# Low part behind the joined maxima, two side scores ahead of a pair's first scores, and the value products of block columns 4 to 7 in one group behind the turn

## The chip, the cores and the metric

The kernel runs on one core of one Trainium2 chip. The metric is device time in microseconds (us), the median of three runs; lower is better.

## The reference, cut to what matters

A layer norm, a differential attention over 8 heads, and a mixture of experts, added up. The change touches the attention alone. For each of the 4 x 8 pairs of batch and head there are two softmaxes over 1024 causal positions, on two halves of the head's channels; their difference is applied to the values:

```python
x = L0_attn_x                                   # (4, 1024, 256)
xn = _layernorm(x, axis=-1)
x = x + _L0_attn_ref(xn, ...) + _L0_ffn_ref(xn, ...)

# _L0_attn_ref
scores = jnp.einsum('bhqd,bhkd->bhqk', q, k) / math.sqrt(dh)
attn = jax.nn.softmax((scores + causal[None, None]).astype(jnp.float32), axis=-1)
attn = attn[:, :nh] - attn[:, nh:] * lmbda
out = jnp.einsum('bhqk,bhkd->bhqd', attn, v)
o = (o32 * jax.lax.rsqrt(jnp.mean(o32 * o32, axis=-1, keepdims=True) + EPS))
```

## The kernel before, in words

The program has four parts one after the other: projections of the tokens and routing, the attention, and the experts' feed-forward. The attention is a software pipeline written out by hand, one order for each engine, with semaphores between them. It goes through 32 pairs n (batch and head); `step(n)` is one pair's turn of it, a loop body holds three steps, and the two softmaxes of a pair are its halves h = 0, 1. The 1024 positions are 8 blocks of 128, and a "block column" c is one block of keys against all queries from c*128 on.

In step n, TensorE (PE) does five kinds of work:

- `score(n, c, h)`, line 831: the transposed scores of block column c into `ps_s[h]`, the negated row maxima being an extra row of the operand `stack`. ScalarE (ACT) takes their exponentials into `probs` (line 919), and GpSimd (POOL) cuts the diagonal block (line 719).
- `value(n, c)`, line 847: values times exponentials into `ps_o`, after the cut. Each call is a row of instruction pairs, one for either half.
- `side(n + 1, m)`, line 807: the scores of the next pair in the other orientation, in 24 parts (m = 0 to 23) of 128 to 512 columns, in the two banks of `ps_x` in turn. VectorE (DVE) takes each part's row maximum (lines 969 and 972). A part can't be written before the maximum of the part two before it is out.
- `turn_max(n + 1)`, line 814: a transposition of the joined maxima `row_max` (DVE line 976, `join_maxima`). DVE negates the result into `max_row` (line 981, `negate_max`), and a DMA of SyncE's (SP) queue, line 615, places it in `stack`, where the next step's first score waits for it (`max_placed`). Side part 1 of the next step overwrites the turned maxima, so it waits for `max_turned`.
- `project(n + 3, half, part)`, line 790: query and key projections of the pair three ahead, in four parts, behind the scores of block columns 4 to 7, into the first bank of `ps_s[0]` (half 0) and `ps_s[1]` (half 1). ACT rounds each half to `qk_hi` (line 912), DVE keeps the remainder `qk_lo` (line 958, `low_part`). The next step's first scores write `ps_s` again and wait for these remainders (`lo_out`). The stack of the pair is built from them by 12 DMAs (line 610).

At the start of a step PE also turns the previous pair's result (`turn_out`, line 855), once DVE has copied `ps_o` to `o_raw` (line 987, `copy_out`), which waits for the last value product of the pair.

Two tables set PE's order. `SIDE[c]` says how many side parts stand before the two scores of block column c, how many behind them, and how many behind the projection. `VALUES[c]` says which value products end block column c. DVE goes through the 24 maxima in order, with the first remainder, `low_part(n + 3, 0)`, behind the maximum of part 19 (`LOW_AT` is 20), and ends with join, negation, second remainder and copy.

The profile of before has the line numbers given here. The changed file is one line shorter at the top, so its lines are one lower: 830 for 831.

Of the kernel before, what the change touches and what calls it, by code (L numbers as in the profile page):

```python
# [22 lines left out]
QB = S // P  # L23
# [26 lines left out]
NPART = len(PARTS)  # L50


SIDE = {0: (0, 2, 1), 1: (0, 1, 0), 2: (2, 2, 0), 3: (2, 2, 0), 4: (2, 0, 2), 5: (2, 0, 2), 6: (2, 0, 2)}
VALUES = {1: (0,), 2: (1,), 3: (2,), 4: (3,), 6: (4, 5), 7: (6, 7)}
PROJECT = {4: (0, 0), 5: (0, 1), 6: (1, 0), 7: (1, 1)}
LOW_AT = NPART - 4
NB = 3


def wait(eng, sem, count):  # L60

    if not isinstance(count, int) or count > 0:
        eng.wait_ge(sem, count)
# [447 lines left out]
def attention(nc, ctx, wqk, pair_weights, xT, xT_dram, v_all, ident, lam_sum, o_dram,  # L511
# [50 lines left out]
    def projection(n, half):  # L562

        if isinstance(n, int) and n < NB:
            return (ps_x, ps_s[0], ps_s[1])[n][:, half * GRP:(half + 1) * GRP]
        return ps_s[half][:, 0:GRP]
# [214 lines left out]
    def _(pe):  # L781
        def project(n, half, chunks=range(DC)):

            pe.wait_ge(w_split, n + 1)
            if chunks[0] == 0 and n >= NB:

                pe.wait_ge(exped, NSTEP * (n - NB) + 2 * (QB // 2 - 1) + half + 1)
            for c in chunks:
                for i, (w, xt) in enumerate(((w_hi, xT_hi), (w_lo, xT_hi), (w_hi, xT_lo))):
                    last = nc.tensor.matmul(projection(n, half), w[:, c, :],  # L790
                                            xt[:, c, bass.ds((n // NH) * S + half * GRP, GRP)],
                                            start=(c == 0 and i == 0), stop=(c == DC - 1 and i == 2))
            if chunks[-1] == DC - 1:
                last.then_inc(projected, 1)

        def side(n, p, m):

            h, i, k0, k1 = PARTS[m]
            if m == 0:
                pe.wait_ge(stacked, 192 * (n + 1))  # L800
            if m == 1:

                wait(pe, max_turned, n)
            before = had_bank(n, m)
            if before >= 0:
                pe.wait_ge(side_max, NPART * n + before + 1)
            last = nc.tensor.matmul(part_bank(n, m)[:, 0:k1 - k0], stack[0:STK, p, Q[h], i * P:(i + 1) * P],  # L807
                                    stack[0:STK, p, K[h], k0:k1], start=True, stop=True)
            last.then_inc(side_scores, 1)

        def turn_max(n, p):

            pe.wait_ge(max_joined, n + 1)
            nc.tensor.transpose(ps_x[0:2 * QB, GRP:GRP + P], row_max[:, p, :], ident[:]).then_inc(max_in_psum, 1)

        def score(n, p, c, h):

            s = 2 * c + h
            if s == 0:
                pe.wait_ge(max_placed, 16 * (n + 1))  # L820
            if s < 2 and isinstance(n, int) and n == 0:
                pe.wait_ge(lo_out, 2 * (s + 2))
            elif s < 2 and not (isinstance(n, int) and n + 2 >= NPAIR):
                pe.wait_ge(lo_out, 2 * (n + 2) + s + 1)
            if not (isinstance(n, int) and n == 0 and s < 2):
                pe.wait_ge(exped, NSTEP * n + s - 1)
            ps = ps_s[h]
            q0 = c * P
            while q0 < S:
                q1 = min((q0 // GRP + 1) * GRP, S)  # L830
                last = nc.tensor.matmul(ps[:, q0:q1], stack[0:STK + 1, p, K[h], c * P:(c + 1) * P],  # L831
                                        stack[0:STK + 1, p, Q[h], q0:q1], start=True, stop=True)
                q0 = q1
            last.then_inc(scored, 1)
# [17 lines left out]
        def turn_out(n):  # L852
            pe.wait_ge(o_copied, n + 1)
            for i in range(QB):
                last = nc.tensor.transpose(ps_o[:, i * P:(i + 1) * P], o_raw[:, i * P:(i + 1) * P], ident[:])
            last.then_inc(o_turned, 1)

        def step(n, p, sides=True, projects=True, turns=True):
            parts = iter(range(NPART) if sides else ())

            def some(count):
                for _, m in zip(range(count), parts):
                    side(n + 1, (p + 1) % NB, m)

            for c in range(QB):
                before, behind, last = SIDE.get(c, (0, 0, 0))
                some(before)
                score(n, p, c, 0)
                score(n, p, c, 1)
                some(behind)  # L870
                if c == 0 and turns:
                    turn_out(n - 1)
                if c in PROJECT and projects:
                    half, part = PROJECT[c]
                    project(n + 3, half, range(part * DC // 2, (part + 1) * DC // 2))
                some(last)
                for v in VALUES.get(c, ()):
                    value(n, p, v)
                if c == 6 and sides:
                    turn_max(n + 1, (p + 1) % NB)  # L880

        for n in range(NB):
            project(n, 0)
# [9 lines left out]
        n = TRIPS * NB + 1  # L893
# [60 lines left out]
    def _(dve):  # L954
        def low_part(n, half):
            cols = slice(half * GRP, (half + 1) * GRP)
            dve.wait_ge(hi_out, 2 * n + half + 1)
            nc.vector.tensor_tensor(qk_lo[:, cols], projection(n, half), qk_hi[:, cols].bitcast(F32), ALU.subtract  # L958
                                    ).then_inc(lo_out, 1)
# [14 lines left out]
        def join_maxima(n, p):  # L974
            dve.wait_ge(side_max, NPART * (n + 1))
            nc.vector.tensor_reduce(row_max[:, p, :], part_max[:, p], AX_X, ALU.max).then_inc(max_joined, 1)

        def negate_max(n):
            dve.wait_ge(max_in_psum, n + 1)
            wait(dve, max_placed, 16 * n)  # L980
            nc.vector.tensor_scalar(max_row[:], ps_x[0:2 * QB, GRP:GRP + P], -1.0, None, ALU.mult
                                    ).then_inc(max_turned, 1)
# [20 lines left out]
        def step(n, p, sides=True, projects=True, turns=True):  # L1003

            for m in range(NPART if sides else 0):
                side_maxima(n + 1, (p + 1) % NB, m)
                if m == 1 and turns:
                    combine(n - 1)
                if m == LOW_AT - 1 and projects:
                    low_part(n + 3, 0)  # L1010
            if sides:
                join_maxima(n + 1, (p + 1) % NB)
                negate_max(n + 1)
            elif turns:
                combine(n - 1)
            if projects:
                low_part(n + 3, 1)
            copy_out(n)
# [25 lines left out]
        n = TRIPS * NB + 1  # L1044
# [561 lines left out]
```

## Time and profile before

| | us |
|---|---|
| median of 3 runs | 1370.1 (1369.67 to 1370.65) |
| the profiled execution | 1371.85 |
| its span, first to last instruction | 1370.1 |
| TensorE (PE) busy in the span | 1210.9 (88%) |
| VectorE (DVE) busy | 866.9 (63%) |
| ScalarE (ACT) busy | 608.3 (44%) |
| GpSimd (POOL) busy | 488.8 (36%) |

Attention steps stand from 123.7 us (the first turn of maxima) to 927.7 us. "Busy" counts an engine as busy from an instruction's start to its modelled end; matmuls overlap, so the distance between two starts tells more of PE than the durations. In the rows below the number in brackets at a row's end is the engine's idle time before the row and what ended it.

### The profile page before, as it was taken

To read this page: it belongs to the slowest core of one execution; us is meant where nothing else is said; L and a number is where in the kernel's file an instruction comes from. 1 tells how busy PE (TensorE), PEld (TensorE's weight loads), DVE (VectorE), ACT (ScalarE), POOL (GpSimd) and SP (SyncE) were. 2 spreads that over 40 slices of the span, in tenths; PEclk is the share of its full clock that TensorE was granted. 3 is DMA by queue.
4 is the path that set the end of the run, shared out by engine and by line. 5 is a ranking of instruction groups with operands and counts; after the bars stand their busy time and mean duration, and the time that the engine had idled before them with its cause. 6 is when DMAs were issued, how large, how long until landed. Compare 5 with 4: busy or idle time off the path is not lost. (4 is left out here: it accounts for less than half of the span.)

```text
span 1370.1 us, 22552 instructions
## 1 busy us (share of the span) xinstructions
PE 1210.9 (88%) x6756; PEld 829.6 (61%) x6756; DVE 866.9 (63%) x2312; ACT 608.3 (44%) x1061; POOL 488.8 (36%) x929
## 2 busy tenths in 40 slices
PE   5527999999999999999999999982998999999985
PEld 4514555555555555555555555442898999888874
DVE  7675666666666666666666666635555555488786
ACT  3204444444444444444444444444666666544431
POOL 0011344444344344443443543430000000377775
PEclk9857999999999999999999999995999999999998
DMA  5406335345344354353453443574455555356763
GB/s 171 149 13 168 101 97 148 91 112 138 86 122 125 86 141 107 97 144 92 115 133 86 130 117 82 141 211 163 155 170 169 170 179 177 106 173 219 249 202 104
DMA packets 155780, 186.34 MB, mean 136 GB/s; under 512 B 50192, under 2 KB 115216, under 8 KB 154640
## 3 DMA queue, kind: packets, MB, share of 16 engines
q1 hardware_dynamic: 142608, 149.24, 39.2%
q0 software_dynamic: 13056, 35.67, 8.1%
q8 instruction: 59, 0.97, 0.3%
q14 instruction: 57, 0.47, 0.1%
HBM read 73.43 MB, written 60.82 MB: 98 GB/s over the span
## 5 line engine op out<-in xcount | busy, mean ns | idle before, releaser
L919 ACT ACTIVATE probs<-ps_s 128x512 f32<-128x512 f32 (+7 forms) x512 | 305.4, 648 | 441.0 <-PE ps_s L831 440.9
L847 PE MATMUL ps_o<-probs,v_ones 128*64 128x512 f32 (+3 forms) x1536 | 292.5, 501 | 2.5 <-POOL probs L719 1.3
L719 POOL TENSOR_SCALAR_AFFINE_SELECT probs<-probs 128x128 f32<-128x128 f32 x512 | 146.7, 294 | 393.4 <-ACT probs L919 388.9
L969 DVE CUSTOM_DVE_ANT_0 masked_part<-ps_x,mask 128x128 bf16<-128x128 f32 x504 | 235.9, 484 | 68.1 <-PE ps_x L807 67.9
L807 PE MATMUL ps_x<-stack 96*128 96x128 f32 x756 | 251.8, 396 | 25.7 <-DVE part_max L972 21.9
L972 DVE TENSOR_REDUCE part_max<-ps_x 128x1 f32<-128x512 f32 x252 | 173.9, 690 | 133.2 <-PE ps_x L807 125.8
L807 PEld LDWEIGHTS ps_x<-stack 96*128 96x128 f32 x756 | 133.5, 190 | 195.0 <-DVE part_max L969 101.2
L1190 POOL DMA_INDIRECT picked<-slot_results,rows x128 | 132.4, 1034 | 299.3 <-DMA slot_results<-ys 255.5
L831 PE MATMUL ps_s<-stack 97*128 97x512 f32 (+3 forms) x768 | 195.0, 362 | 18.1 <-DMA stack<-max_row 15.3
L847 PEld LDWEIGHTS ps_o<-probs,v_ones 128*64 128x64 f32 x1536 | 93.7, 136 | 113.9 <-issue 79.2
L831 PEld LDWEIGHTS ps_s<-stack 97*128 97x128 f32 x768 | 125.6, 191 | 45.7 <-DMA stack<-max_row 22.8
L742 POOL DMA_INDIRECT slot_tokens<-token,token_rows x128 | 126.5, 988 | 47.7 <-issue 44.3
L1535 PE MATMUL ps_h<-we_hi,xs_hi 128*128 x288 | 91.1, 316 | 14.7 <-issue 14.7
L790 PE MATMUL ps_s<-xT,wq_hi 128*128 128x512 f32 x248 | 98.7, 402 | 3.2 <-POOL wq_lo L725 3.2
L1466 PE MATMUL ps_h<-xg,we_hi 128*128 128x512 f32 x256 | 87.4, 403 | 0.0
L1535 PE MATMUL ps_h<-w_lo_all,xs_hi 128*128 x288 | 82.5, 287 | 0.0
L1535 PE MATMUL ps_h<-we_hi,xs_lo 128*128 x288 | 81.8, 284 | 0.0
L1391 DVE TENSOR_TENSOR gT_lo<-ps_c,gT_hi 128x256 fp32r<-128x256 f32 x72 | 30.5, 424 | 67.4 <-ACT gT_hi L1257 67.3
L958 DVE TENSOR_TENSOR qk_lo<-ps_s,qk_hi 128x512 fp32r<-128x512 f32 x62 | 42.5, 688 | 47.7 <-ACT qk_hi L912 47.7
L1535 PEld LDWEIGHTS ps_h<-we_hi,xs_hi 128*128 128x128 f32 x288 | 55.4, 192 | 24.9 <-issue 22.8
L1370 DVE SCALAR_TENSOR_TENSOR res<-picked,gate,res 128x256 f32<-128x256 f32 x128 | 52.0, 477 | 11.6 <-DMA picked<-slot_results,rows 11.6
L1263 ACT ACTIVATE ys<-ps_y 128x512 f32<-128x512 f32 x72 | 43.0, 597 | 31.0 <-PE ps_y L1555 31.0
(186 smaller groups left out, 1947.6 us busy)
## 6 DMA issues: line engine op xcount, KB each, us to landing
stack<-qk_hi SPq DMA_DIRECT2D x256, 128.0 KB
xs<-slot_tokens SPq DMA_DIRECT2D x72, 256.0 KB, 2.9
slot_results<-ys SPq DMA_DIRECT2D x72, 256.0 KB, 2.0
stack<-qk_lo SPq DMA_DIRECT2D x128, 128.0 KB
tokens_turned<-xT SPq DMA_DIRECT2D x32, 256.0 KB, 3.5
xg<-tokens_turned SPq DMA_DIRECT2D x8, 1024.0 KB, 8.0
x_in<-in_L_attn_x SPq DMA_DIRECT2D x8, 512.0 KB, 4.2
wq_raw<-in_L_attn_wqk SPq DMA_DIRECT2D x32, 128.0 KB, 3.2
```

Of the source, the lines that this page charges most:

```text
L719: pool.affine_select(out=probs[:, at, q0:q0 + P], in_=probs[:, at, q0:q0 + P], compare_op=ALU.is_ge, fill=0.0, base=0, pattern=[[1, P]], c ...
L742: pool.indirect_dma_start(out=slots, out_offset=bass.IndirectOffsetOnAxis(ap=token_rows[:, p, k:k + 1].bitcast(U32), axis=0), in_=token[:, ...
L790: last = nc.tensor.matmul(projection(n, half), w[:, c, :], xt[:, c, bass.ds((n // NH) * S + half * GRP, GRP)], start=(c == 0 and i == 0), ...
L807: last = nc.tensor.matmul(part_bank(n, m)[:, 0:k1 - k0], stack[0:STK, p, Q[h], i * P:(i + 1) * P], stack[0:STK, p, K[h], k0:k1], start=Tru ...
L831: last = nc.tensor.matmul(ps[:, q0:q1], stack[0:STK + 1, p, K[h], c * P:(c + 1) * P], stack[0:STK + 1, p, Q[h], q0:q1], start=True, stop=True)
L847: last = nc.tensor.matmul(ps_o[h * 64:(h + 1) * 64, q0:q1], v_ones[:, p, c, :], probs[:, at, first:first + q1 - q0], start=(c == 0), stop= ...
L919: nc.scalar.activation(probs[:, at, q0:q1], ps_s[h][:, c * P:S], ACT.Exp, scale=SCALE).then_inc(exped, 1)
L969: nc.vector.tensor_tensor_reduce(masked_part[:, m % 4, 0:width], part, mask[:, GRP - width:GRP], 1.0, -3e38, ALU.add, ALU.max, out).then_i ...
L972: nc.vector.tensor_reduce(out, part, AX_X, ALU.max).then_inc(side_max, 1)
L1190: pool.indirect_dma_start(out=picked[:, u % 2, j, k], out_offset=None, in_=slot_out, in_offset=bass.IndirectOffsetOnAxis(ap=rows[:, at:at ...
L1466: last = nc.tensor.matmul(ps_h[e % 2][:, i, :], w[:, E + e, at:at + H], xg[:, g % 2, a, c, :], start=(k == 1), stop=(k == 3 * DC))
L1535: last = nc.tensor.matmul(ps_hs(i)[:, j], a[:, i % 2, j, c], w[:, mine, span].rearrange("p e n -> p (e n)"), start=(k == 1), stop=(k == 3 ...
```

## The change

Three edits of the attention's order, none of which adds or removes an instruction:

1. PE: side parts 0 and 1 of a step move from behind the two scores of block column 0 to before them.
2. PE: the value products of block columns 4 and 5 leave block column 6 and join those of 6 and 7 at the pair's end. `turn_max` moves from behind block column 6 to behind the scores and the projection of block column 7, ahead of the four value products.
3. DVE: `low_part(n + 3, 0)` moves from behind the maximum of part 19 to between the join and the negation.

```diff
-SIDE = {0: (0, 2, 1), 1: (0, 1, 0), 2: (2, 2, 0), 3: (2, 2, 0), 4: (2, 0, 2), 5: (2, 0, 2), 6: (2, 0, 2)}
-VALUES = {1: (0,), 2: (1,), 3: (2,), 4: (3,), 6: (4, 5), 7: (6, 7)}
+SIDE = {0: (2, 0, 1), 1: (0, 1, 0), 2: (2, 2, 0), 3: (2, 2, 0), 4: (2, 0, 2), 5: (2, 0, 2), 6: (2, 0, 2)}
+VALUES = {1: (0,), 2: (1,), 3: (2,), 4: (3,), 7: (4, 5, 6, 7)}
 PROJECT = {4: (0, 0), 5: (0, 1), 6: (1, 0), 7: (1, 1)}
-LOW_AT = NPART - 4
@@ TensorE, step
                 some(last)
+                if c == QB - 1 and sides:
+                    turn_max(n + 1, (p + 1) % NB)
                 for v in VALUES.get(c, ()):
                     value(n, p, v)
-                if c == 6 and sides:
-                    turn_max(n + 1, (p + 1) % NB)
@@ VectorE, step
                 if m == 1 and turns:
                     combine(n - 1)
-                if m == LOW_AT - 1 and projects:
-                    low_part(n + 3, 0)
             if sides:
                 join_maxima(n + 1, (p + 1) % NB)
+                if projects:
+                    low_part(n + 3, 0)
                 negate_max(n + 1)
```

TensorE's queue in the kernel before, from side parts 22 and 23 (`ps_x`, 512 columns) over the end of a pair to the next pair's first scores (`ps_s`, waiting for `max_placed`); `ps_o<-probs` are value products:

```order
L807 MATMUL ps_x<-stack 128x512 [waits side_max] x2
L847 MATMUL ps_o<-probs,v_ones 64x512 [waits cut]
L847 MATMUL ps_o<-probs,v_ones 64x384 [waits cut]
L814 MATMUL ps_x<-ident,row_max 16x128 [waits max_joined]
L831 MATMUL ps_s<-stack 128x128 [waits exped] x2
L790 MATMUL ps_s<-xT,wq_hi 128x512 [waits w_split]
L847 MATMUL ps_o<-probs,v_ones 64x256 [waits cut]
L847 MATMUL ps_o<-probs,v_ones 64x128 [waits cut]
L831 MATMUL ps_s<-stack 128x512 [waits exped,lo_out,max_placed]
L807 MATMUL ps_x<-stack 128x128 [waits stacked]
L807 MATMUL ps_x<-stack 128x256 [waits max_turned]
L855 MATMUL ps_o<-ident,o_raw 128x128 [waits o_copied]
```

The same place of TensorE's queue in the changed kernel (rows that only repeat a kind are left out of both):

```order
L806 MATMUL ps_x<-stack 128x512 [waits side_max] x2
L830 MATMUL ps_s<-stack 128x128 [waits exped] x2
L789 MATMUL ps_s<-xT,wq_hi 128x512 [waits w_split]
L813 MATMUL ps_x<-ident,row_max 16x128 [waits max_joined]
L846 MATMUL ps_o<-probs,v_ones 64x512 [waits cut]
L846 MATMUL ps_o<-probs,v_ones 64x384 [waits cut]
L846 MATMUL ps_o<-probs,v_ones 64x256 [waits cut]
L846 MATMUL ps_o<-probs,v_ones 64x128 [waits cut]
L806 MATMUL ps_x<-stack 128x128 [waits stacked]
L806 MATMUL ps_x<-stack 128x256 [waits max_turned]
L830 MATMUL ps_s<-stack 128x512 [waits exped,lo_out,max_placed]
L854 MATMUL ps_o<-ident,o_raw 128x128 [waits o_copied]
```

All four value products now stand between the turn and the next pair's first scores, and so do the two small side parts; between side parts 22 and 23 and the turn only two short scores and a projection are left.

VectorE's queue in the kernel before, from the maximum of part 19 (256 columns) to the copy of the result:

```order
L969 ISA masked_part,part_max<-ps_x,mask 128x256 [waits side_scores]
L958 TENSOR_TENSOR qk_lo<-ps_s,qk_hi 128x512 [waits hi_out]
L972 TENSOR_REDUCE part_max<-ps_x 128x1 [waits side_scores]
L969 ISA masked_part,part_max<-ps_x,mask 128x384 [waits side_scores]
L972 TENSOR_REDUCE part_max<-ps_x 128x1 [waits side_scores]
L969 ISA masked_part,part_max<-ps_x,mask 128x512 [waits side_scores]
L976 TENSOR_REDUCE row_max<-part_max 128x16 [waits side_max]
L981 TENSOR_SCALAR max_row<-ps_x 16x128 [waits max_placed,max_in_psum]
L958 TENSOR_TENSOR qk_lo<-ps_s,qk_hi 128x512 [waits hi_out]
L987 COPY o_raw<-ps_o 128x1024 [waits o_turned,pv_done]
```

VectorE's queue at the same place in the changed kernel:

```order
L968 ISA masked_part,part_max<-ps_x,mask 128x256 [waits side_scores]
L971 TENSOR_REDUCE part_max<-ps_x 128x1 [waits side_scores]
L968 ISA masked_part,part_max<-ps_x,mask 128x384 [waits side_scores]
L971 TENSOR_REDUCE part_max<-ps_x 128x1 [waits side_scores]
L968 ISA masked_part,part_max<-ps_x,mask 128x512 [waits side_scores]
L975 TENSOR_REDUCE row_max<-part_max 128x16 [waits side_max]
L957 TENSOR_TENSOR qk_lo<-ps_s,qk_hi 128x512 [waits hi_out]
L980 TENSOR_SCALAR max_row<-ps_x 16x128 [waits max_placed,max_in_psum]
L957 TENSOR_TENSOR qk_lo<-ps_s,qk_hi 128x512 [waits hi_out]
L986 COPY o_raw<-ps_o 128x1024 [waits o_turned,pv_done]
```

The first remainder has gone from ahead of the maxima of parts 20 to 23 to ahead of the negation. ScalarE's, GpSimd's and SyncE's queues are the same in both kernels.

## Rows read from the trace of the kernel before

**Rows 1.** Busy time by stage: stretch, length, then engines, PE's granted clock, DMA.
```profile
135.00:480.00 345.00, 328.82 (x1607) 185.17 (x1606) 224.52 (x674) 150.43 (x261) 149.13 (x334) 1.00 0.43 111
480.00:880.00 400.00, 380.95 (x1849) 213.96 (x1849) 260.52 (x781) 174.60 (x299) 173.88 (x389) 1.00 0.44 113
927.00:953.00 26.00, 2.97 (x16) 2.34 (x15) 16.33 (x22) 14.09 (x19) 1.08 (x2) 0.52 0.56 189
```
**Rows 2.** Waits of PE, 135 to 855 us: total, times, longest.
```profile
PE ps_x L807 <- DVE part_max L972: 19.4, 29, 0.7
PE ps_s L831 <- DMA stack<-max_row: 13.0, 28, 0.9
```
**Rows 3.** Timeline of PE, one period: start, length, instruction, idle before.
```profile
502.55 0.28 PE L814 MATMUL ps_x<-ident,row_max 128*16 128x128 f32 x1
...
504.99 1.20 PE L831 MATMUL ps_s<-stack 97*128 97x512 f32 x4 [0.44 <-DMA stack<-max_row]
506.03 0.39 PE L807 MATMUL ps_x<-stack 96*128 96x128 f32 x2
506.29 1.09 PE L855 MATMUL ps_o<-ident,o_raw 128*128 128x128 f32 x8
507.14 0.42 PE L807 MATMUL ps_x<-stack 96*128 96x384 f32 x1
507.40 1.03 PE L831 MATMUL ps_s<-stack 97*128 97x384 f32 x4
508.27 0.39 PE L807 MATMUL ps_x<-stack 96*128 96x512 f32 x1
508.70 1.94 PE L847 MATMUL ps_o<-probs,v_ones 128*64 128x512 f32 x8
...
523.56 0.78 PE L807 MATMUL ps_x<-stack 96*128 96x512 f32 x2 [0.67 <-DVE part_max L972]
...
525.13 0.94 PE L807 MATMUL ps_x<-stack 96*128 96x512 f32 x2
526.00 1.72 PE L847 MATMUL ps_o<-probs,v_ones 128*64 128x512 f32 x8
527.66 0.28 PE L814 MATMUL ps_x<-ident,row_max 128*16 128x128 f32 x1
527.69 0.42 PE L831 MATMUL ps_s<-stack 97*128 97x128 f32 x2
...
528.78 0.87 PE L847 MATMUL ps_o<-probs,v_ones 128*64 128x256 f32 x8
530.11 1.20 PE L831 MATMUL ps_s<-stack 97*128 97x512 f32 x4 [0.45 <-DMA stack<-max_row]
```
**Rows 4.** Timeline of PE, the stretch 525.62 to 525.99: side part 23 alone.
```profile
525.58 0.50 PE L807 MATMUL ps_x<-stack 96*128 96x512 f32 x1
```
**Rows 5.** Timeline of DVE, end of the same pair.
```profile
523.77 0.68 DVE L958 TENSOR_TENSOR qk_lo<-ps_s,qk_hi 128x512 fp32r<-128x512 f32 x1
524.37 0.68 DVE L972 TENSOR_REDUCE part_max<-ps_x 128x1 f32<-128x512 f32 x1
...
525.64 0.69 DVE L972 TENSOR_REDUCE part_max<-ps_x 128x1 f32<-128x512 f32 x1
...
527.00 0.19 DVE L976 TENSOR_REDUCE row_max<-part_max 128x16 f32<-128x32 f32 x1
527.97 0.28 DVE L981 TENSOR_SCALAR max_row<-ps_x 16x128 fp32r<-16x128 f32 x1 [0.79 <-PE ps_x L814]
...
530.13 1.22 DVE L987 COPY o_raw<-ps_o 128x1024 f32<-128x1024 f32 x1
```
**Rows 6.** Timeline of ACT from 507 us: the exponential of half 1, column 0.
```profile
506.68 1.02 ACT L919 ACTIVATE probs<-ps_s 128x1024 f32<-128x1024 f32 x1
```
**Rows 7.** The first turn, where PE waits for the join: DVE, then PE.
```profile
123.46 0.19 DVE L976 TENSOR_REDUCE row_max<-part_max 128x16 f32<-128x32 f32 x1
...
123.70 0.38 PE L814 MATMUL ps_x<-ident,row_max 128*16 128x128 f32 x1 [1.63 <-DVE row_max L976]
```

## The prediction

> **What bounds the kernel now.** I read four views in this order. The stage table first: from 135 to 880 us PE is busy for 95% of the time at a granted clock of 1.00, and no other engine for more than 66% [rows 1]. So PE's order is what counts there, and only its idle time can be won. The waits of PE second: in the attention it waits for two things, each once in a pair: a side part for a row maximum (19.4 us over 29 times, 0.67 us each) and the first score for the placed maxima (13.0 us over 28 times, 0.46 us each) [rows 2]. PE's timeline third: from one turn of the maxima to the next (502.55 to 527.66) a step takes 25.11 us, and the pieces recur at the same distances, 504.99 and 530.11 for the first score [rows 3]. A gain of a tenth of a microsecond in a step is then a gain of 3 us in all. DVE's timeline last: at the end of a pair the maxima of parts 20 to 23, the join, the turn, the negation, the DMA and the first score are a chain that PE waits for [rows 5].
>
> I take the pair that ends at 530 us as the pattern, and side part 22 at 525.13 us as the fixed point, since what stands before it doesn't move: the 0.67 us wait at 523.56 is that of part 20 for part 18's maximum [rows 3], and the remainder stood behind part 19's, later than that. I expect that wait to stay. From 525.13 to the next pair's first value product, whose kind stood at 508.70, one period on 533.81, a step now takes 8.68 us. I work out the same distance for the changed order.
>
> **Edit 3, the remainder behind the join.** It occupied DVE from 523.77 to 524.37, 0.60 us from start to start [rows 5]. The maximum of part 20 can start when the part is out of PE, about 0.5 us behind its start at 523.56, so at 524.1 instead of 524.37. Part 21's maximum then ends 0.26 us sooner, and side part 23, which waited for it, starts about 0.2 us sooner than 525.58 [rows 4]. But part 22's maximum starts at 525.64, when part 22 is out of PE, and 23's stands behind it; both stay, so the join still starts at 527.00 and ends at 527.19 [rows 5]. The price: the remainder now stands between join and negation, so the negation starts at 527.19 + 0.60 = 527.79 at the earliest, and ends at 528.07.
>
> **Edit 2, the turn and the value products.** Before, the turn stood at 527.66, 0.47 us behind the join's end, because value products 4 and 5 held PE. Where PE has waited for a join, the turn came 0.05 us behind its end (123.46 + 0.19 = 123.65, turn at 123.70) [rows 7]. Now PE has only part 23, two short scores and a projection in front of it: scores and projection took 527.69 to 528.78, 1.09 us, so PE is ready at about 526.6. It waits some 0.7 us, a new idle time, and turns at 527.24, which is 0.42 us sooner than now.
>
> From the turn to the first score two paths run side by side:
>
> - The maxima: negation done at 528.07. Before, it was done at 527.97 + 0.28 = 528.25 and the score came at 530.11, 1.86 us later [rows 3, 5]. So the placed maxima allow the score at 528.07 + 1.86 = 529.93.
> - PE: into the value products, 0.10 us (the score behind a turn came 0.03 us later, and the step from part 3 at 508.27 to the value product at 508.70 was 0.43 us where 512 columns go by in 0.23, thus 0.20 for the change of kind; I take the middle) [rows 3]. Products 4 and 5: 526.00 to 527.66, 1.66 us, less 0.10 for leaving the kind, 1.56. Products 6 and 7: 0.87 us from first start to last end, of which 0.17 is the tail of the last one, 0.70. Leaving the kind and the first small part slowed by it: 0.21. The two side parts: 506.03 to 506.29, of which 0.08 us was a wait for the copy, 0.18. The sum is 2.75, so PE is at the score at 529.99.
>
> The later one decides: 529.99 against 530.11 now, 0.12 us won. The wait for the placed maxima falls from 0.45 us to nothing. The join of two groups of value products into one pays part of that: in before, PE changed kind six times in a step and now five.
>
> The change of kind is the one cost that no row shows in its new place. Behind a turn it lies between 0.03 and 0.43 us (the whole step from part 3 to value product, nothing taken off) [rows 3]; I take 0.10, being nearest to the score that follows the turn. At 0.43 the score would be at 530.32.
>
> **Edit 1, the small parts before the first scores.** They cover PE while it would wait for the maxima, and no longer stand behind the scores. Behind the score comes the turn of the result: value products end at 527.24 + 0.10 + 1.56 + 0.87 = 529.77, the copy takes 1.22 us plus 0.10 for the two semaphores, so the turn of the result can start at 531.09. PE is there at 529.99 + 1.04 = 531.03 (504.99 to 506.03) [rows 3, 5]. Not a loss. Then the second pair of scores: before, PE came to score (1, 1) 2.82 us behind the first score (507.40 with 0.18 and 0.23 us for its first two instructions, 507.81). Now it could be there in about 2.64 us, but this score overwrites what the exponential of half 1 reads, and that one ended at 506.68 + 1.02 = 507.70, 2.71 us behind the first score [rows 6]; with the semaphore, 2.76. So of the 0.18 us that the parts leave only 0.06 is won: the value product comes 3.65 us behind the first score instead of 3.71. The cut of the diagonal stays ahead of it: 507.70 plus two semaphores and its 0.3 us is 508.2, against 508.70.
>
> **The sum.** 529.99 + 3.65 = 533.64 against 533.81: 0.17 us a step. The turn stands in 31 steps, which makes 5.3 us. Two of these steps have no projection, which lengthens the new wait but leaves its end at the join; I count them the same. All of it is on the path: the experts' part starts when the attention's block ends, and its PE is idle for most of the stretch from 927 to 953 us with DVE busy for 16.33 of the 26 us [rows 1], after the last step, so that stretch moves as a whole. The span becomes 1370.1 - 5.3 = 1364.8. The profiled execution took 1371.85 us with this span, 1.75 us above the median of the runs; the saving is the same for both, so the predicted median is 1370.1 - 5.3 = 1364.8 us.
>
> A rule that speaks against the change: the granted clock is 1.00 from 135 to 880 us, the 2.4 GHz level, through two idle times of 0.67 and 0.45 us in every step, and 0.52 on the mean of 927 to 953 us, where PE worked for 2.97 us of 26 [rows 1]. In the changed order the idle times are 0.67 and about 0.7 us, 3.7 us apart. The Trainium skill (TensorE: Matmul & The Clock Gate, "A second HAM failure mode: psum-queue depth-cycling") says that frequent short idle times between groups of matmuls can make the clock swing between its levels. The trace so far does not bear it out at 1.1 us of idle time a step; should it happen with 1.4 us, it is the last rival below.
>
> **The rivals.**
>
> - No change. The block of value products ends 0.08 to 0.26 us later than I take. Then the first score stands at 530.07 to 530.25, the value product at 533.72 to 533.90, against 533.81: within 0.09 us a step, 1370 us. For it: each change from part to value product shows 0.20 us. Against it: PE's weights for the value product can be there, since PE waits at the turn.
> - Larger gain. PE comes to the value products right behind the turn (0.03 us) and leaves them without the 0.21: the score is then bound by the maxima, 529.93, and if part 20 to 22 also move up with a freer DVE, the join comes up to 0.26 us sooner (what part 20's maximum gains). That is 0.06 + 0.26 more, 0.4 to 0.5 us a step, some 14 us, 1356. Half of it gives 1360.5. Against it: part 22 starts behind the projection, which does not move.
> - Slower. The value products stand behind a turn that waits, in the same queue, so PE idles 0.7 us with finished exponentials on hand, and everything behind pays if the block is longer than I take. All its costs at their upper ends are 0.43 + 1.66 + 0.87 + 0.39 = 3.35 us from turn to score, the score at 530.59, the value product at 534.24: 0.43 us lost, 13 us in all. It decides from a value block 0.17 us longer than mine on; at 0.10 us beyond that a step loses 0.1 us, 1373 us. For it: 0.7 us of idle time is more than the 0.45 that goes. Against it: the pieces of the block are measured.
> - The clock falls to its 1.2 GHz level around the turn: PE's 5 us of work there take twice as long, 5 us a step, 1500 us and more.
>
> **The numbers.** About 0.2% (2.7 us) is what a measurement of this kernel can tell from no change, 0.09 us a step. Forecast, 0.10 to 0.25 us a step, 0.57; no change 0.22; larger gain 0.11; slower 0.09; clock 0.01. Of the larger gain all, and of the forecast nearly all (0.56), is faster by over 0.2%: 0.67. Within: 0.23. Slower: 0.10. The range is 1359.5 (0.34 us a step) to 1371.5, where half of the slower case begins to count.
>
> **What will show it.** In the page, PE's busy time falls a little (fewer changes of kind) or stays. In the timeline the turn stands 0.05 us behind the join's end with 0.6 to 0.9 us of idle time before it; in PE's waits `row_max` appears with about 20 us over 28 times, `stack<-max_row` shrinks to under 3 us, `part_max` stays near 19. From turn to score 2.70 to 2.80 us (2.45 before), from score to value product 3.65 (3.71), step 24.94 us (25.11). The forecast is wrong if the turn is not 2.11 us behind side part 22, if the first value product stands more than 0.25 us behind the turn, or if the first score waits for the placed maxima by more than 0.1 us.

## The result, and the profile after

| | before | changed |
|---|---|---|
| median of 19 runs (us) | 1372.18 | 1365.31 |
| ratio of the changed kernel to before | | 0.9948 (0.9937 to 0.9960) |
| span of the profiled execution (us) | 1370.1 | 1363.9 |
| PE busy in it (us) | 1210.9 | 1208.5 |

The change makes the kernel 0.5% faster. The 19 runs of each were made beside each other; the runs of before shown ahead of the prediction were three of them. The forecast was 5.3 us less; the ratio says 7.1 us of 1372, the two spans 6.2 us.

The stage table of the changed kernel (stretch, length, busy time of PE, its weight loads, DVE, ACT, POOL, PE's granted clock, DMA share, GB/s), to be held against [rows 1]:

```profile
480.00:880.00 400.00, 381.92 (x1867) 215.33 (x1869) 260.07 (x787) 176.45 (x303) 175.55 (x393) 0.99 0.44 116
922.00:948.00 26.00, 3.05 (x13) 2.66 (x14) 16.19 (x22) 14.09 (x19) 0.72 (x1) 0.52 0.47 158
```

The same 400 us hold more of PE's work (1867 matmuls instead of 1849), and the stretch behind the attention has the same content, 5 us sooner. PE's waits from 135 to 855 us, to be held against [rows 2]:

```profile
PE ps_x L806 <- DVE part_max L971: 19.4, 29, 0.7
PE ps_x L813 <- DVE row_max L975: 11.5, 29, 0.4
```

The wait for the placed maxima has gone, the wait for the maximum of part 18 has stayed to the tenth, and the turn now waits for the join, 0.40 us each time.

PE's timeline of the changed kernel from side part 22 (521.96) to the next pair's first value product (530.33), to be held against [rows 3]:

```profile
521.96 0.69 PE L806 MATMUL ps_x<-stack 96*128 96x512 f32 x2
522.50 0.34 PE L830 MATMUL ps_s<-stack 97*128 97x128 f32 x2
...
523.98 0.28 PE L813 MATMUL ps_x<-ident,row_max 128*16 128x128 f32 x1 [0.40 <-DVE row_max L975]
524.18 2.38 PE L846 MATMUL ps_o<-probs,v_ones 128*64 128x512 f32 x16
526.49 0.50 PE L806 MATMUL ps_x<-stack 96*128 96x128 f32 x2
526.82 1.10 PE L830 MATMUL ps_s<-stack 97*128 97x512 f32 x4
527.88 1.09 PE L854 MATMUL ps_o<-ident,o_raw 128*128 128x128 f32 x8
528.73 0.42 PE L806 MATMUL ps_x<-stack 96*128 96x384 f32 x1
528.99 1.17 PE L830 MATMUL ps_s<-stack 97*128 97x384 f32 x4
530.00 0.40 PE L806 MATMUL ps_x<-stack 96*128 96x512 f32 x1
530.33 1.08 PE L846 MATMUL ps_o<-probs,v_ones 128*64 128x512 f32 x4
```

Turn, one block of 16 value instructions, two small parts, first scores: that is the new order. From part 22 to the value product it is 8.37 us; before it was 8.68. DVE in the same place, against [rows 5]:

```profile
522.40 0.69 DVE L971 TENSOR_REDUCE part_max<-ps_x 128x1 f32<-128x512 f32 x1 [0.30 <-PE ps_x L806]
...
523.73 0.19 DVE L975 TENSOR_REDUCE row_max<-part_max 128x16 f32<-128x32 f32 x1
523.84 0.68 DVE L957 TENSOR_TENSOR qk_lo<-ps_s,qk_hi 128x512 fp32r<-128x512 f32 x1
524.43 0.27 DVE L980 TENSOR_SCALAR max_row<-ps_x 16x128 fp32r<-16x128 f32 x1
524.63 0.67 DVE L957 TENSOR_TENSOR qk_lo<-ps_s,qk_hi 128x512 fp32r<-128x512 f32 x1
526.61 1.22 DVE L986 COPY o_raw<-ps_o 128x1024 f32<-128x1024 f32 x1 [1.30 <-PE ps_o L846]
```

Both remainders are now done before the value products end, and the copy starts 0.05 us behind the last one.

A step, from turn to turn, takes 24.80 us instead of 25.11 (the medians over the loop). The spans add up as follows, from the starts of the turns: from the first to the 29th turn 696.96 us instead of 705.28, 8.3 us won; the three last distances, 75.74 instead of 75.80, nothing won in all; up to the first turn 0.9 us lost, and behind the last 1.25 us lost. That makes 6.2. The "nothing" hides two parts: the last step that still has a projection took 24.80 us instead of 25.45 (a usual step of before is 25.11; the 0.34 us above it are unexplained), and the two behind it, which have none, took 24.50 and 26.45 instead of 26.02 and 24.33, so 0.60 us more.

### The profile page after: what moved, and what is told of

Read it like the earlier page. It is cut to its first block and busy times, and to the rows that moved or that the text cites. A ratio compares the mean times of both kernels' runs of the same rounds, so it can differ in the third digit from the quotient of the medians.

```text
span 1363.9 us, 22553 instructions
## 1 busy us (share of the span) xinstructions
PE 1208.5 (89%) x6756; PEld 829.1 (61%) x6756; DVE 863.1 (63%) x2312; ACT 608.5 (45%) x1061; POOL 488.1 (36%) x929
## 5 line engine op out<-in xcount | busy, mean ns | idle before, releaser
L846 PE MATMUL ps_o<-probs,v_ones 128*64 128x512 f32 (+3 forms) x1536 | 288.4, 504 | 0.2 <-DVE o_b L999 0.2
L806 PE MATMUL ps_x<-stack 96*128 96x128 f32 x756 | 248.2, 397 | 25.3 <-DVE part_max L971 21.9
L830 PEld LDWEIGHTS ps_s<-stack 97*128 97x128 f32 x768 | 128.7, 192 | 29.2 <-ACT probs L918 14.4
L986 DVE COPY o_raw<-ps_o 128x1024 f32<-128x1024 f32 x32 | 39.2, 1225 | 59.7 <-PE ps_o L846 59.7
```

The lines of the kernel that those rows point to most:

```text
L846: last = nc.tensor.matmul(ps_o[h * 64:(h + 1) * 64, q0:q1], v_ones[:, p, c, :], probs[:, at, first:first + q1 - q0], start=(c == 0), stop= ...
```

## The experiments

For each run the table gives the median step and, within it, distances in us: from part 22 to the turn, and from the turn to the end of the negation, to the first score, to the end of the exponential of half 1, to the end of the combination (`o_b`, on DVE) and to the first value product; then the median landing of the DMA that places the maxima, counted from its issue. They are medians over some 25 steady steps of each trace, which repeat to a few hundredths but for one to three steps in a run.

| kernel | step | 22 to turn | negated | score | exp. half 1 | combined | value | DMA |
|---|---|---|---|---|---|---|---|---|
| before | 25.11 | 2.53 | 0.59 | 2.45 | 5.15 | 6.05 | 6.15 | 1.78 |
| changed (edits 1, 2, 3) | 24.80 | 2.01 | 0.73 | 2.85 | 5.45 | 6.22 | 6.35 | 1.91 |
| edit 1 alone | 25.12 | 2.54 | 0.59 | 2.45 | 5.16 | 6.05 | 6.16 | 1.79 |
| edit 2 alone | 25.10 | 2.12 | 0.59 | 2.93 | 5.63 | 6.45 | 6.55 | 2.26 |
| edit 3 alone | 24.87 | 2.28 | 0.59 | 2.45 | 5.16 | 6.05 | 6.15 | 1.79 |
| edits 2, 3 | 24.78 | 2.00 | 0.73 | 2.72 | 5.43 | 6.24 | 6.35 | 1.93 |
| before, remainder behind 21 | 24.86 | 2.28 | 0.59 | 2.45 | 5.16 | 6.05 | 6.15 | 1.79 |
| edit 2, scatters moved | 24.87 | 2.11 | 0.59 | 2.51 | 5.22 | 6.22 | 6.32 | 1.78 |
| changed, scatters moved | 24.79 | 2.00 | 0.73 | 2.85 | 5.45 | 6.22 | 6.35 | 1.78 |
| changed, half copy | 24.80 | 2.01 | 0.73 | 2.85 | 5.45 | 6.04 | 6.35 | 1.92 |
| changed, parts 20, 21 later | 24.76 | 2.10 | 0.73 | 2.86 | 5.57 | 6.22 | 6.46 | 2.06 |
| the last two together | 24.63 | 2.10 | 0.73 | 2.85 | 5.45 | 6.22 | 6.35 | 1.78 |
| and the old order at the end | 24.63 | 2.10 | 0.73 | 2.85 | 5.45 | 6.22 | 6.35 | 1.78 |

("The last two together" is the changed kernel with moved scatters and with parts 20 and 21 later.)

### Edit 2 alone

```diff
-VALUES = {1: (0,), 2: (1,), 3: (2,), 4: (3,), 6: (4, 5), 7: (6, 7)}
+VALUES = {1: (0,), 2: (1,), 3: (2,), 4: (3,), 7: (4, 5, 6, 7)}
# and turn_max behind the projection of block column 7
```

> Edit 2 alone: the value products of block columns 4 to 7 behind the turn; small parts behind the first scores and the first remainder behind part 19, as before. A step took 25.11 us before and 24.80 in the changed kernel. Theory (result chain): what sets the first value product of the next pair is the way last value product -> copy of ps_o -> turn of the result -> combination -> ob_done, and edit 2 shortens it since the second remainder no longer stands between the last value product and the copy (0.47 us before, 0.05 now). Then edit 2 alone carries most: a step of 24.85 to 24.92, ratio about 0.995 to 0.996. Rival (the placed maxima, which only all three edits together take off the path): the first score still waits for the maxima, and a step is 25.0 or more, ratio 0.998 or more.

Measured: 0.9989 (0.9975 to 1.0003), a step of 25.10. The rival is right: in this kernel edit 2 alone is worth nothing. The turn does come 0.41 us sooner behind part 22, but the first value product comes 0.40 us later behind the turn. Its timeline:

```profile
529.21 0.28 PE L813 MATMUL ps_x<-ident,row_max 128*16 128x128 f32 x1 [0.23 <-DVE row_max L975]
529.42 2.38 PE L846 MATMUL ps_o<-probs,v_ones 128*64 128x512 f32 x16
532.17 1.20 PE L830 MATMUL ps_s<-stack 97*128 97x512 f32 x4 [0.37 <-DMA stack<-max_row]
```

The first score still waits 0.37 us for the placed maxima, though the negation ended as soon behind the turn as before (0.59). The DMA took longer: 2.26 us from issue to landing on the median instead of 1.78. That was in nobody's account, and the scatter runs below go after it.

### Edit 1 alone

```diff
-SIDE = {0: (0, 2, 1), 1: (0, 1, 0), ...
+SIDE = {0: (2, 0, 1), 1: (0, 1, 0), ...
```

> Edit 1 alone: side parts 0 and 1 ahead of the first scores, all else as before. Theory (result chain): the first score stays at the placed maxima, 2.45 us behind the turn, the copy and the combination don't move, a step stays at 25.08 to 25.11, ratio 0.999 to 1.000. Rival (PE's order there is the bound, the small parts fill the 0.45 us wait): a step of 24.9 to 25.0, ratio 0.996 to 0.998.

Measured: 1.0004 (0.9990 to 1.0017), a step of 25.12. The wait recorded for the maxima is gone, 0.3 us in all instead of 13.0, and the time is the same:

```profile
PE ps_x L807 <- DVE part_max L972: 18.7, 28, 0.7
PE ps_s L831 <- DMA stack<-max_row: 0.3, 1, 0.3
```

The two small parts stand in the wait now, but the first score stays at 2.45 us behind the turn, for the DMA sets it. An idle time can be filled without anything being won.

### Edit 3 alone

```diff
                 if m == 1 and turns:
                     combine(n - 1)
-                if m == LOW_AT - 1 and projects:
-                    low_part(n + 3, 0)
             if sides:
                 join_maxima(n + 1, (p + 1) % NB)
+                if projects:
+                    low_part(n + 3, 0)
                 negate_max(n + 1)
```

> Edit 3 alone: the first remainder behind the join, all else as before. Theory (both chains begin with PE): part 23 starts 0.2 us sooner, so value products 4 to 7, the turn, the projection and with it the second remainder, the copy, all move up 0.15 to 0.2 us, and the negation, now behind the remainder, ends 0.15 to 0.2 sooner too: a step of 24.92 to 24.97, ratio 0.995 to 0.997. Rival (the prediction's account, in which edit 3 has only a price of 0.25 us between join and negation): no gain or a loss, a step of 25.1 to 25.3.

Measured: 0.9950 (0.9930 to 0.9970), a step of 24.87, a little better than expected. Edit 3 alone brings 0.24 of the 0.31 us. In the times of whole runs it can't be told from all three edits (0.9948); what edits 1 and 2 add to it shows in the steady steps of the traces alone. The rows of PE:

```profile
521.28 0.69 PE L807 MATMUL ps_x<-stack 96*128 96x512 f32 x2
521.91 1.72 PE L847 MATMUL ps_o<-probs,v_ones 128*64 128x512 f32 x8
523.56 0.28 PE L814 MATMUL ps_x<-ident,row_max 128*16 128x128 f32 x1
```

Parts 22 and 23 take 0.63 us to the value products instead of 0.87 (525.13 to 526.00 in [rows 3]), since part 23 no longer waits for part 21's maximum; this wait was too short for a row of its own in the list of waits. Everything behind keeps its distance from the turn to the hundredth. The negation ends at 0.59 as before: the remainder lies in the idle time that DVE had there anyway (0.79 us, [rows 5]).

### Edits 2 and 3, without edit 1

Against the changed kernel:

```diff
-SIDE = {0: (2, 0, 1), 1: (0, 1, 0), ...
+SIDE = {0: (0, 2, 1), 1: (0, 1, 0), ...
```

> Edits 2 and 3 without edit 1 (side parts 0 and 1 behind the first scores again). Theory (result chain): the first score comes about 0.25 us sooner and waits about 0.1 us for the placed maxima, but the turn of the result still stands behind the copy, so the next value product does not move: a step of 24.78 to 24.84, as with all three. Rival (edit 1 is what hides the wait for the maxima and so makes the gain): a step of 25.0 or more, ratio 0.998 or more.

Measured: 0.9939 (0.9918 to 0.9961), a step of 24.78. Edit 1 is worth nothing in the changed kernel either. The first score comes at 2.72 instead of 2.85, as soon as the maxima are placed, and the next value product still stands at 6.35.

### The remainder behind part 21

```diff
-LOW_AT = NPART - 4
+LOW_AT = NPART - 2
```

> The kernel before with the first remainder two parts later, behind the maximum of part 21 instead of part 19; nothing else. Theory (edit 3 gains since part 21's maximum, which part 23 waits for, comes out in time): part 23 starts 0.24 us behind part 22 instead of 0.45, all behind it moves up, and the join, 0.2 us later now, is still in time for the turn: a step of 24.86 to 24.92, as with edit 3 alone (24.87), ratio 0.995. Rival (it gains since the remainder no longer stands ahead of the join): a step of 25.05 to 25.11, ratio 0.999 to 1.000.

Measured: 0.9946 (0.9929 to 0.9963), a step of 24.86. Two parts later on DVE, still ahead of the join, and the whole gain of edit 3 is there. DVE's rows show that what counts is that part 21 is done before the remainder:

```profile
521.49 0.69 DVE L972 TENSOR_REDUCE part_max<-ps_x 128x1 f32<-128x512 f32 x1 [0.26 <-PE ps_x L807]
522.10 0.55 DVE L969 CUSTOM_DVE_ANT_0 masked_part<-ps_x,mask 128x384 bf16<-128x384 f32 x1
...
522.57 0.68 DVE L958 TENSOR_TENSOR qk_lo<-ps_s,qk_hi 128x512 fp32r<-128x512 f32 x1
```

### Edit 2 with the scatters moved

The exponentials and cuts of block column 7 come sooner with edit 2, and behind them GpSimd issues two scatters of a token tile. In the trace of edit 2 alone, the first one's packets start from 1.15 to 1.85 us behind the issue of the maxima's DMA (the expectation below says 1.0 to 1.75); in the kernel before none of them starts before 2.5 us.

```diff
-                if c < 2:
+                if c < TOP_K:
                     scatter_token(n, p, c)
 ...
-            for k in range(2, TOP_K):
-                scatter_token(n, p, k)
# all else as with edit 2 alone
```

> Edit 2 alone, and GpSimd's third and fourth scatter of a pair's token tile moved from the pair's end to behind the cuts of block columns 2 and 3. With edit 2 alone a step took 25.10 us, and the DMA of the maxima landed 2.26 us behind its issue instead of 1.78. Theory (collision with the scatters, whose packets stand in the DMA engines from 1.0 to 1.75 us behind the issue): landing back at 1.8 us, the first score about 0.4 us sooner, a step of 24.80 to 24.92, ratio 0.995. Rival (collision with the stack's DMAs, which edit 2 also brings forward to 1.2 us behind the issue): landing stays at 2.1 to 2.3, a step of 25.05 to 25.10.

Measured: 0.9960 (0.9945 to 0.9975), a step of 24.87, landing at 1.78. The stack's DMAs are issued 1.20 us behind the maxima's in both runs, so it was the scatters. The packets of the maxima's DMA themselves start 1.18 us behind its issue in this run and 1.42 us with edit 2 alone. Two rows of the profile show it, the times from issue to landing of this DMA in the kernel with edit 2 alone:

```profile
DMA to landing us min/median/max: 1.8/2.3/3.0
```

and with the scatters moved:

```profile
DMA to landing us min/median/max: 1.8/1.8/2.7
```

So with the scatters out of its way edit 2 brings 0.24 us as well; alone it lost all of it to a collision that it made itself. The kernel before with nothing but the scatters moved was not run; its DMA landed after 1.78 us already.

### The changed kernel with the scatters moved

The same edit of GpSimd's order, on all three edits:

```diff
-                if c < 2:
+                if c < TOP_K:
                     scatter_token(n, p, c)
# and the two scatters at the pair's end go, as in the run before this one
```

> The changed kernel with the same two scatters moved to block columns 2 and 3. Theory (result chain: the first score does not wait for the maxima, the next value product waits for the combination): landing falls from 1.91 to 1.8 us and nothing comes of it, a step of 24.78 to 24.82. Rival (the collision still costs the changed kernel): a step of 24.7 or less.

Measured: 0.9926 (0.9906 to 0.9945) against before, a step of 24.79. Landing fell from 1.91 to 1.78 and the steady step did not move, as expected: with edit 3 the negation ends 0.14 us later against the turn, and with edit 1 the score comes later, so there is slack. The span was 1358.3, though, 5.6 us under the changed kernel's; only 0.6 us of that lies between first and last turn, and this run's interval overlaps that of the changed kernel. I do not count it as a gain.

### The changed kernel with half a copy

```diff
-            nc.vector.tensor_copy(o_raw[:], ps_o[:]).then_inc(o_copied, 1)
+            nc.vector.tensor_copy(o_raw[:, 0:GRP], ps_o[:, 0:GRP]).then_inc(o_copied, 1)
# and o_raw is filled once ahead of the loop; half of the attention's result is left out
```

> The changed kernel with only the first half of ps_o copied to o_raw (so half of the attention's result is left out), the copy taking 0.6 us instead of 1.22. Theory (result chain): the turn of the result starts when PE is there, about 0.13 us sooner, the combination ends as much sooner, and the next value product moves up by 0.05 to 0.13 us, where the exponential of half 1 takes over: a step of 24.68 to 24.76. Rival (exponentials bound the step): 24.78 to 24.82.

Measured: 0.9939 (0.9922 to 0.9957), a step of 24.80. The theory (result chain) falls, for the changed kernel: the rival's step came. The combination ends 0.18 us sooner and the value product does not move. Together with the other rows this gives a rule for this kernel, read from the table afterwards, that fits every row of it to 0.02 us: the first value product comes 0.90 us behind the exponential of half 1 or 0.10 us behind the combination, whichever is later. In before, 5.15 + 0.90 = 6.05 and 6.05 + 0.10 = 6.15: the combination. In the changed kernel 5.45 + 0.90 = 6.35 and 6.22 + 0.10 = 6.32: the exponential, by 0.03. Where the two are further apart the rule is better shown: here 6.35 against 6.14, and in the kernel with edit 2 and moved scatters 6.12 against 6.32. DVE's row in before for the combination's last operation has its end at 508.19 + 0.41 = 508.60, and the value product stood at 508.70 [rows 3]:

```profile
508.19 0.41 DVE L1000 TENSOR_TENSOR o_b<-ps_o,rlam 128x256 f32<-128x256 f32 x1
```

### Parts 20 and 21 behind the scores of block column 6

```diff
-5: (2, 0, 2), 6: (2, 0, 2)}
+5: (2, 0, 2), 6: (0, 2, 2)}
```

> The changed kernel with side parts 20 and 21 behind the two scores of block column 6 instead of ahead of them. Part 20 waits 0.67 us for part 18's maximum; the two scores (0.24 us) would stand in that wait. Theory: parts 20 and 21 do not move, the projection and part 22 come 0.3 us sooner, VectorE is free for it (it idles 0.30 us there), so the join and all behind it come 0.25 to 0.3 us sooner: a step of 24.5 to 24.6, ratio against before about 0.989. Rival (the exponentials of block column 6 or VectorE's maxima bound it): a step of 24.75 or more.

Measured: 0.9931 (0.9912 to 0.9950), a step of 24.76. The number is the rival's and so is half of the reason. The wait for part 18's maximum shrank from 0.67 to 0.42 us, as meant; but part 23 now waits for part 21 again (0.43 us behind part 22 instead of 0.24), which takes 0.1 back, and the turn moved against the scatters, so the DMA landed at 2.06 and the score waited, which takes another 0.1.

### Both together

```diff
-5: (2, 0, 2), 6: (2, 0, 2)}
+5: (2, 0, 2), 6: (0, 2, 2)}
-                if c < 2:
+                if c < TOP_K:
# and the two scatters at the pair's end go
```

> The changed kernel with parts 20 and 21 behind the scores of block column 6 and the two scatters in block columns 2 and 3, together. With the first alone a step took 24.76 us, the DMA of the maxima landed after 2.06 us and the first score waited for it. Theory (collision with the scatters, which a first score only 0.1 us in hand feels): landing back at 1.78, first score 2.84 us behind the turn without a wait, exponential of half 1 ends 0.1 us sooner: a step of 24.64 to 24.68. Rival (the order of the parts has nothing more to give): 24.74 to 24.78. Span about 1356, ratio 0.989 to 0.992.

Measured: 0.9899 (0.9880 to 0.9917), 1360.46 us beside 1372.84, a step of 24.63. The collision costs this order 0.13 us a step, and moving the scatters gives it back, as the theory said. This interval lies clear of the changed kernel's (0.9937 to 0.9960), so these two further edits are worth another 0.5% in the times too.

### The three last steps in the old order

The steps without a projection have four waits in a row. In the changed kernel the last of them is the turn's:

```profile
865.85 0.61 PE L806 MATMUL ps_x<-stack 96*128 96x512 f32 x2 [0.32 <-DVE part_max L971]
867.13 0.79 PE L806 MATMUL ps_x<-stack 96*128 96x512 f32 x2 [0.67 <-DVE part_max L971]
868.41 1.26 PE L806 MATMUL ps_x<-stack 96*128 96x512 f32 x2 [0.26 <-DVE part_max L971]
870.84 0.38 PE L813 MATMUL ps_x<-ident,row_max 128*16 128x128 f32 x1 [0.85 <-DVE row_max L975]
```

and its stage table has the clock at its 1.2 GHz level in two stretches:

```profile
868.40:875.20 6.80, 5.95 (x19) 2.84 (x21) 2.21 (x7) 0.82 (x4) 3.24 (x7) 0.50 0.34 93
895.70:902.50 6.80, 5.95 (x21) 2.70 (x21) 2.04 (x6) 0.49 (x2) 2.82 (x6) 0.50 0.42 126
```

The clock fell at 868.40, so behind the first three of these waits and ahead of the fourth, which lies in the stretch at the lower level. The kernel before has the same first three waits in this step, no wait at the turn, and a stretch half as long; in its next step the three waits came again and the clock stayed up. Its rows of the timeline, and the last one of the stage table:

```profile
873.73 0.62 PE L807 MATMUL ps_x<-stack 96*128 96x512 f32 x2 [0.33 <-DVE part_max L972]
875.02 0.78 PE L807 MATMUL ps_x<-stack 96*128 96x512 f32 x2 [0.67 <-DVE part_max L972]
876.30 1.27 PE L807 MATMUL ps_x<-stack 96*128 96x512 f32 x2 [0.26 <-DVE part_max L972]
880.45 0.28 PE L814 MATMUL ps_x<-ident,row_max 128*16 128x128 f32 x1
876.70:880.10 3.40, 3.40 (x10) 1.05 (x9) 1.60 (x6) 0.00 (x0) 0.37 (x2) 0.51 0.05 19
```

```diff
-                if c == QB - 1 and sides:
+                if c == QB - 1 and sides and projects:
                     turn_max(n + 1, (p + 1) % NB)
-                for v in VALUES.get(c, ()):
+                for v in (VALUES if projects else VALUES_LATE).get(c, ()):
                     value(n, p, v)
+                if c == 6 and sides and not projects:
+                    turn_max(n + 1, (p + 1) % NB)
```

`VALUES_LATE` is the table of before.

> As the one before, but in the three last steps, which have no projection, TensorE's order is the old one: value products 4 and 5 and the turn behind block column 6, value products 6 and 7 at the end. In the changed kernel these steps have waits of 0.33, 0.67, 0.27 and 0.85 us one after the other, and the granted clock is at its 1.2 GHz level for 6.8 us in two of them, where before it was for 3.4 us in one. Theory (the wait of 0.85 us for the join, with the value products behind it, is what brings the second 3.4 us): the 1.2 GHz stretches there shrink to 3.4 us each or fewer, the three last distances between turns add up to about 75.0 us instead of 75.75 (before 75.8). Rival (other waits bring it, or it is chance): 6.8 us stretches stay, the sum stays above 75.5. Steps before that are as in the one before.

Measured: 0.9880 (0.9862 to 0.9899), 1356.48 us, the fastest of all. The three last distances add up to 74.48 us, beside 75.96 in the run before this one, and the 75.0 expected. In its stage table one short stretch is left at the lower level:

```profile
840.00:891.00 51.00, 47.59 (x222) 23.97 (x222) 32.95 (x100) 19.67 (x33) 20.01 (x46) 0.99 0.45 127
889.60:893.00 3.40, 3.40 (x15) 1.10 (x11) 0.71 (x4) 0.49 (x2) 0.64 (x3) 0.50 0.00 0
```

That is one execution of each. The intervals of the two versions overlap (0.9880 to 0.9917 and 0.9862 to 0.9899), so the 1.5 us are shown by the traces and not by the times. The theory holds for the first of the two steps: the three waits ahead are the same (0.32, 0.43 and 0.50 us in the run before, 0.32, 0.44 and 0.51 here), the run before then waited 0.99 us for the join, in which the clock fell for 6.8 us, and here there is no such wait and no fall. The 3.4 us of the second step are there in both. Since the edit moves the value products too, the wait for the join is the likely cause and not the only thing that changed.

## Why the prediction was right, point by point

- **Direction and size.** Forecast 1364.8 with 1359.5 to 1371.5, measured 1365.31. Against the median that before had beside it (1372.18) the saving is 7 us instead of 5.3. A steady step gained 0.31 us and not 0.17 (the join 0.10 sooner than forecast, the way from turn to score 0.10 longer, from score to value product 0.14 shorter), and the part outside the steady steps, counted as unmoved, took back 2.1 us. So the good agreement of the total is partly luck, two errors that cancel. In a step, 0.31 lies above the forecast's own 0.10 to 0.25.
- **The wait for part 18's maximum stays.** Right: 19.4 us over 29 times in both.
- **Part 23 starts 0.2 us sooner, join unchanged.** Right for part 23 (0.24 behind part 22 instead of 0.45). The join's end stood 1.96 us behind part 22 and not 2.06: part 22 left PE sooner when part 23 followed without a pause. DVE took it up 0.44 us behind its start instead of 0.51. This 0.1 was missed.
- **The turn stands 0.05 us behind the join's end.** Right (523.92 to 523.98). Its idle time is 0.40 in the profile and not 0.7. The distance from the last projection matmul to the turn was 0.80 us, and the profile counts idle time only from that matmul's modelled end.
- **Remainder as a price between join and negation.** The negation was to end 0.83 us behind the turn (527.24 to 528.07) and ended at 0.73, since the remainder began 0.11 us behind the join's start and not 0.19. It cost nothing, as forecast. In the kernel with edit 3 alone it is even free of this 0.14. But the accounts gave edit 3 only the 0.2 us of part 23 without following what this is worth alone. It is three quarters of the gain.
- **From turn to first score 2.75 us.** Mis-sized: 2.85. The change of kind behind the turn cost 0.20 (523.98 to 524.18), not 0.10; a change from part to value product was the better guide than the score that follows the turn: 525.58 to 526.00 [rows 3, 4] is 0.42 us, less 0.23 for the columns. The row that the prediction used, 508.27 to 508.70, held a wait as well, as the next point says.
- **From first score to value product 3.65 us.** Mis-sized: 3.51. The exponential of half 1 does bound it now, as said. But a first score that has not waited is 0.1 us shorter (1.10 instead of 1.20 us in the rows), so that exponential ended 2.60 us behind it and not 2.71. And the 3.71 of before, from which the 0.94 us from exponential to value product was taken, held a wait of 0.1 us for the combination, which `value` has in its code (`ob_done`) and which I had not followed.
- **Edit 2 as the carrier, edit 1 as the cover of the wait.** This step failed. Alone, edit 1 is worth nothing (1.0004), edit 2 nothing (0.9989), edit 3 0.5% (0.9950). Edit 2 sends GpSimd's scatters into the time of the maxima's DMA, and the prediction held GpSimd's queue to be unchanged since its order was. On top of edit 3 it brings 0.09 us a step (24.87 to 24.78): there the scatter's packets start 0.87 us behind the issue of the maxima's DMA instead of 1.15, and this DMA lands after 1.93 us instead of 2.26. Edit 3, which the accounts gave only a price and the 0.2 us of part 23, carried the gain in its place.
- **The two steps without projection counted the same.** Wrong: they lost 0.60 us together. The clock rival was given 0.01 for the steady steps, where it did not come (2.4 GHz from 134.6 to 868.4 us), but it came in small in these: 6.8 us at 1.2 GHz in each, where before had 3.4 us in one. The six traces that have edit 2 with parts 20 and 21 in their old place all show 6.8 us twice. The Trainium skill (TensorE: Matmul & The Clock Gate, "A second HAM failure mode: psum-queue depth-cycling") says that frequent short idle times between groups of matmuls can make the clock swing between its levels; the trace agrees, for the clock fell behind waits of 0.32, 0.67 and 0.26 us. The prediction looked at the steady steps alone.
- **Its signs of being wrong.** One of three came: the turn stands 2.02 us behind part 22 and not 2.11. The value product follows the turn by 0.20 us, under the 0.25, and the first score waits for nothing. Of what was to show, the wait for `row_max` was 11.5 us over 29 times and not about 20, and a step 24.80 us and not 24.94.
- **The losses of 0.9 us ahead of the first turn and 1.25 us behind the last** are left open. The programs are the same there. Over the thirteen traces the first turn stands between 123.55 and 124.68 us and the rest behind the last turn takes 462.4 to 467.2 us, with no order by kernel.

## What to carry to other kernels

When several small edits go together, work out each alone, against everything that its engine's neighbours do sooner because of it: an engine whose order is unchanged still moves in time, and its DMAs with it. A wait in the profile can be filled with work without gain when what ends it stands elsewhere, and a stall too short to be listed (0.2 us of part 23) can be worth more than one that is. Where one point closes the loop of a pipeline, list all its waits from the code and find the one that comes last before and after the change.

## What the runs showed of the hardware

- A DMA of 8 KB took 1.78 us from issue to landing. With a scatter's packets in the DMA engines from 1.15 us behind its issue on, it took 2.26, from 1.0 us on 2.06, from 0.87 us on 1.91 to 1.93, and with the scatters elsewhere 1.78 again.
- A 512-column matmul of the parts was taken up by VectorE 0.44 us behind its start when the next one followed at once (0.24 us behind, in the changed kernel), and 0.50 to 0.51 us when that one waited (0.43 to 0.45 us behind, in the kernel before and with parts 20 and 21 later).
- In the changed kernel's steps without projection the clock fell to its 1.2 GHz level behind PE's waits of 0.32, 0.67 and 0.26 us, and stayed there for 6.8 us, a wait of 0.85 us among them; the kernel before, without that last wait, had 3.4 us in one such step and none in the next. The steady steps, with waits of 0.67 and 0.40 us, stayed at 2.4 GHz.
